# Weight conversions of 512 rows cut into pieces of 128 rows, and two PSUM banks exchanged

## Chip, cores and metric

One Trainium2 chip, 8 cores. Each core runs the same program on its own batch element of 2048 tokens, with no exchange between cores. The metric is the device time in microseconds of the slowest core.

## What is computed

A transformer block with attention and a dense mixture of experts in parallel. D = 2048, 16 heads of 128, E = 8 experts, all of which are computed for every token.

```python
def attn(x, Wq, bq, Wk, bk, Wv, bv, Wo, bo):     # causal, 16 heads
    q, k, v = x @ Wq.T + bq, x @ Wk.T + bk, x @ Wv.T + bv
    ...
    return y @ Wo.T + bo

def ffn(x, ...):
    logits = x @ router_w + router_b
    # full_w: softmax weights of the top 2 experts, 0 for the others
    h = einsum('td,edf->etf', x, expert_w) + expert_b[:, None, :]
    combined = einsum('etf,te->tf', silu(h), full_w)
    y = x + (combined @ proj_w + proj_b)
    return norm_w * (y / sqrt(mean(y * y) + 1e-6))

xn = layernorm(x)
out = x + attn(xn, ...) + ffn(xn, ...)
```

All inputs are f32. `expert_w` is 8 x 2048 x 2048, each of `Wq`, `Wk`, `Wv`, `Wo` and `proj_w` (`pw` in the kernel) is 2048 x 2048.

## The kernel before

The program is written as a list of operations with named reads and writes. Each engine runs its operations in the order in which they stand in the list; a helper works out the semaphore waits. A DMA is issued by SyncE (`SYNC`) or GpSimd (`GPSIMD`), and the engine that issues it waits, in its own order, for what the DMA needs. Semaphores in the set `CLOSED` (line 84), `d_pwc` and `d_qkc` among them, are waited for at their final count: a reader of any part waits for all DMAs on them. All matrix products are recorded by `mm` (line 243 in the profile), all DMAs by `dma` (line 248).

The stages, in order:

1. Layer norm of x, 16 tiles of 128 tokens, transposed into `xnT` (bf16, kept in SBUF), and the router, up to about 297 us.
2. *First expert stage*, half 0 of the tokens (8 tiles, `hf = 0`), lines 434 to 509. Over experts `e_i` (8) and chunks `fc` of 512 columns (4): 32 blocks. In a block the 2048 rows of contraction come in four quarters `dq`: GpSimd loads 512 x 512 f32 of `ew` and casts to bf16 into a slot of `wring`, a ring of three, and TensorE does 32 matmuls with it, over the 8 token tiles, into the 8 banks `pbk0` to `pbk7`. The last quarter goes tile by tile, with a bias matmul from `ebr`, a silu on the scalar engine (line 492) and a weighted addition into `comb` on the vector engine (line 504).
3. *First projection stage*, in two halves `q` of 4 tiles. The f32 tile `comb` is transposed by TensorE, four 128 x 128 pieces to a bank, in turn in banks 6 and 7 (`pkc`, line 517); bank 6 is copied to `cT` by the vector engine, bank 7 by the scalar engine. Then `cT` is multiplied with `pw` in bf16, loaded by SyncE from the DRAM tensor `pwb` (line 546), chunk c = 0 and 2 in banks 0 to 3, c = 1 and 3 in banks 4 to 7. The sum with the normalized input is formed at line 582, the RMS norm and the residual at lines 595 to 622, with x loaded a second time by GpSimd (`xcst`).
4. Second expert stage and second projection stage, the same for half 1 (`hf = 1`).
5. Attention, over pairs of heads. SyncE loads 128 rows of `Wq`, `Wk` and `Wv` in bf16 from the DRAM tensor `wqk` (line 690). Then the output projection with `Wo` (line 753).

`pwb` and `wqk` are filled during the expert stages by DMAs from GpSimd that read f32 from DRAM and write bf16 to DRAM. They wait for nothing. Each converts 512 rows of 2048 (4 MB read, 2 MB written). The four of `pw` are issued at the start of experts 2 to 5 of half 0 (line 438), the sixteen of `Wq`, `Wk`, `Wv`, `Wo` in pairs at the start of experts 6 and 7 of half 0 and 0 to 5 of half 1 (line 447). In GpSimd's program they stand behind the last weight load of the block before, and ahead of the `ebr` load (line 454) and the first weight load (line 461) of the next.

Of the kernel before, what the change touches and what calls it, by code (L numbers as in the profile page):

```python
# [162 lines left out]
def build_program(cfg, phases='ABPCD'):  # L163
# [269 lines left out]

    for hf in range(2):
        for e_i in range(E):
            if hf == 0 and 2 <= e_i < 6:
                pc = e_i - 2
                dma(GPSIMD, dpwb[pc * (D // 4):(pc + 1) * (D // 4), :],
                    dpw[pc * (D // 4):(pc + 1) * (D // 4), :], "d_pwc",
                    (), [("pwb", pc)])  # L440
            bidx = hf * E + e_i
            for cc in range(2):
                pc = (bidx - 6) * 2 + cc
                if 0 <= pc < 16:
                    w4, ch = pc // 4, pc % 4
                    dW4 = [dWq, dWk, dWv, dWo][w4]
                    dma(GPSIMD,
                        dwqk[w4 * D + ch * (D // 4):
                             w4 * D + (ch + 1) * (D // 4), :],
                        dW4[ch * (D // 4):(ch + 1) * (D // 4), :], "d_qkc",  # L450
                        (), [("wqk", pc)])
            for fc in range(n_fc):
                esl = (e_i * n_fc + fc) % 2
                dma(GPSIMD, ebr[esl][:],
                    deb[0:1, e_i * D + fc * 512: e_i * D + (fc + 1) * 512],
                    f"d_eb{esl}", (), [("ebr", esl)])
                for dq in range(n_dt // 4):
                    sl = next_wslot()
                    src = dew[e_i, dq * 512:(dq + 1) * 512,
                              fc * 512:(fc + 1) * 512]  # L460
                    dma(GPSIMD,
                        wring[sl].ap().rearrange("p (u f) -> p u f", u=4),
                        src.rearrange("(u p) f -> p u f", p=128),
                        f"d_w{sl}", (), [("wsl", sl)])
                    last = dq == n_dt // 4 - 1
                    if not last:
                        for u in range(4):
                            j = dq * 4 + u
                            for il in range(n_th):
                                tt = hf * n_th + il  # L470
                                mm(pbk[il][:, 0:512],
                                   xnT_j(j)[:, tt * 128:(tt + 1) * 128],
                                   wring[sl][:, u * 512:(u + 1) * 512],
                                   j == 0, False,
                                   [("xnT", tt, j // 4), ("wsl", sl)],
                                   [("pk", il)])
                        continue
                    for il in range(n_th):
                        tt = hf * n_th + il
                        for u in range(4):  # L480
                            j = dq * 4 + u
                            mm(pbk[il][:, 0:512],
                               xnT_j(j)[:, tt * 128:(tt + 1) * 128],
                               wring[sl][:, u * 512:(u + 1) * 512],
                               j == 0, False,
                               [("xnT", tt, j // 4), ("wsl", sl)],
                               [("pk", il)])
                        mm(pbk[il][:, 0:512], ones_bf[:], ebr[esl][:],
                           False, True, [("onesb",), ("ebr", esl)],
                           [("pk", il)])  # L490
                        ssl = il % 2
                        sop(lambda e, il=il, ssl=ssl: e.activation(  # L492
                                silu_sb[ssl][:], pbk[il][:, 0:512], AF.Silu),
                            [("pk", il)], [("silu", ssl)])
                        co = comb[:, il * D + fc * 512:
                                  il * D + (fc + 1) * 512]
                        wcol = fullw[:, tt * E + e_i: tt * E + e_i + 1]
                        if e_i == 0:
                            def f_ac(e, co=co, wcol=wcol, ssl=ssl):
                                return e.tensor_scalar_mul(co, silu_sb[ssl][:],  # L500
                                                           wcol)
                        else:
                            def f_ac(e, co=co, wcol=wcol, ssl=ssl):
                                return e.scalar_tensor_tensor(  # L504
                                    co, silu_sb[ssl][:], wcol, co,
                                    ALU.mult, ALU.add)
                        vop(f_ac, [("silu", ssl), ("fullw", tt),
                                   ("comb", il, fc)],
                            [("comb", il, fc)])
# [3 lines left out]
        for q in range(n_q):  # L513
            for iq in range(n_tq):
                il = q * n_tq + iq
                for jg in range(n_dt // 4):
                    pkc = 6 + (jg % 2)
                    for u in range(4):
                        j = jg * 4 + u
                        mm(pbk[pkc][:, u * 128:(u + 1) * 128],  # L520
                           comb[:, il * D + j * 128: il * D + (j + 1) * 128],
                           sIf[:], True, True,
                           [("comb", il, (j * 128) // 512), ("If",)],
                           [("pk", pkc)])
                    def f_ev(e, iq=iq, jg=jg, pkc=pkc):
                        srcp = pbk[pkc].ap().rearrange("p (u f) -> p u f", u=4)
                        dstp = cT.ap().rearrange("p (j t) -> p j t", j=n_dt)[
                            :, jg * 4:(jg + 1) * 4, iq * 128:(iq + 1) * 128]
                        if hasattr(e, "tensor_copy"):
                            return e.tensor_copy(dstp, srcp)  # L530
                        return e.copy(dstp, srcp)
                    if jg % 2 == 0:
                        vop(f_ev, [("pk", pkc)], [("cT", iq, jg)])
                    else:
                        sch.add(SCALAR, f_ev, reads=[("pk", pkc)],
                                writes=[("cT", iq, jg)])
            for c in range(n_fc):
                cb = (c % 2) * 4
                cursl = None
                for fj in range(n_dt):  # L540
                    if fj % 4 == 0:
                        cursl = next_wslot()
                        srcw = dpwb[(fj // 4) * 512:(fj // 4 + 1) * 512,
                                    c * 512:(c + 1) * 512]
                        fq = fj // 4
                        dma(SYNC,
                            wring[cursl].ap().rearrange("p (u f) -> p u f", u=4),
                            srcw.rearrange("(u p) f -> p u f", p=128),
                            f"d_v{cursl}",
                            [("pwb", (fq * 512) // (D // 4)),  # L550
                             ("pwb", min(3, ((fq + 1) * 512 - 1) // (D // 4)))],
                            [("wsl", cursl)])
                    for iq in range(n_tq):
                        mm(pbk[cb + iq][:, 0:512],
                           cT[:, fj * n_tq * 128 + iq * 128:
                              fj * n_tq * 128 + (iq + 1) * 128],
                           wring[cursl][:, (fj % 4) * 512:(fj % 4 + 1) * 512],
                           fj == 0, False,
                           [("cT", iq, fj // 4), ("wsl", cursl)],
                           [("pk", cb + iq)])  # L560
# [120 lines left out]
    for hp in range(NH // 2):  # L681
        for hh in range(2):
            h = 2 * hp + hh
            o = hh * S
            for w, (dst, dk) in enumerate([(QT, "QT"), (KT, "KT"),
                                           (VT, "VT")]):
                sl = next_wslot()
                wrow = h * 128
                pc0 = w * 4 + (wrow // (D // 4))
                dma(SYNC, wring[sl][:, 0:D],  # L690
                    dwqk[w * D + wrow: w * D + wrow + 128, :],
                    f"d_v{sl}", [("wqk", pc0)], [("wsl", sl)])
                for jg in range(n_dt // 4):
                    pk7 = 6 + (jg % 2)
                    for u in range(4):
# [49 lines left out]
        if hp == NH // 2 - 1 and "D" in phases:  # L745
# [3 lines left out]
            sch.handoff([("WoT", jj) for jj in range(n_dt)], XNT_ALL)  # L749
            for rb in range(n_dt):  # L750
                sl = next_wslot()
                pc0 = 12 + (rb * 128) // (D // 4)
                dma(SYNC, wring[sl][:, 0:D],
                    dwqk[3 * D + rb * 128: 3 * D + rb * 128 + 128, :],
                    f"d_v{sl}", [("wqk", pc0)], [("wsl", sl)])
                for jg in range(n_dt // 4):
                    pkw = 6 + (jg % 2)
                    for u in range(4):
# [186 lines left out]
```

How the kernel before makes its waits and increments, by code:

```python
            def emit(eng):  # L124
                for op in streams[engname]:
                    for (s, cnt) in op["waits"]:
                        eng.wait_ge(sems[s], cnt)
                    if op["drain"]:
                        eng.drain()
                    inst = op["fn"](eng)
                    if op["sem"] is not None:
                        inst.then_inc(sems[op["sem"]],
                                      16 if op["dma_sem"] else 1)
                if engname == SYNC:
                    for nm in sorted(final_counts):
                        if nm.startswith(("d_out", "d_o2")):
                            eng.wait_ge(sems[nm], final_counts[nm])
```

## Time and profile before

| | us |
|---|---|
| runs before the change | 5140.81 and 5148.22, median 5144.52 |
| the profiled execution, its own time | 5147.97 |
| its span on the slowest core (core 2) | 5146.4 |
| spans of cores 0 to 7 | 5104.1, 5144.0, 5146.4, 5102.1, 5105.1, 5143.3, 5137.6, 5107.0 |
| mean granted TensorE clock, cores 0 to 7 | 0.920 to 0.925 |

| engine of core 2 | busy us | share |
|---|---|---|
| TensorE matmuls | 4208.5 | 82% |
| vector engine | 1166.0 | 23% |
| scalar engine | 1007.5 | 20% |
| GpSimd | 307.7 | 6% |

The profile is one execution. PE is TensorE, PEld its weight load, DVE the vector engine, ACT the scalar engine, POOL GpSimd, SP SyncE. In brackets behind an instruction stand the idle time before it on its engine and what ended it. The granted clock is a share of full speed.

### The profile page before, as it was taken

The page shows a single profiled execution, that of the slowest core. Times are in us where ns is not written, and L with a number is a line of the kernel's source. Part 1 is how long each engine was busy: PE and PEld are TensorE (multiplying, and loading weights), DVE is VectorE, ACT ScalarE, POOL GpSimd, SP SyncE. Part 2 cuts the span into 40 slices and gives each one's busy share as a digit, 9 for nine tenths or more (in the row PEclk, how much of TensorE's full clock was granted, in tenths as well). Part 3 has the DMA queues.
Part 4 walks back from the last instruction along what each step waited for, and adds up shares of the span by engine and source line. Part 5 has one row for each costly group of instructions (what it writes and reads, how often), then busy time and mean ns, then how long its engine had stood idle before and what let it go on. Part 6 is the DMA issues. An engine that isn't in the chain of part 4 may idle for free.

```text
span 5146.4 us, 52189 instructions; the slowest of 8 cores (5102.1 to 5146.4 us)
## 1 busy us (share of the span) xinstructions
PE 4208.5 (82%) x18262; PEld 1738.8 (34%) x18602; DVE 1166.0 (23%) x1883; ACT 1007.5 (20%) x1781; POOL 307.7 (6%) x479
## 2 busy tenths in 40 slices
PE   1289999988952999999997558888888888887988
PEld 1134333333430333333443323323333232333233
DVE  4521111111222111111112231212122121215111
ACT  4411111111221111111112204040321404030400
POOL 0001011110011111110110100000000000000000
PEclk9999999999976999999998779898999989897999
DMA  4134655566456656655454520000000000001033
GB/s 96 50 50 67 81 79 81 82 90 90 100 138 126 98 88 90 90 83 92 68 71 111 136 80 9 25 5 21 13 13 17 9 25 5 21 13 66 25 115 123
DMA packets 222385, 339.64 MB, mean 66 GB/s; under 512 B 15618, under 2 KB 188082, under 8 KB 216754
## 3 DMA queue, kind: packets, MB, share of 16 engines
q0 software_dynamic: 155408, 201.47, 26.7%
q1 hardware_dynamic: 66722, 134.82, 8.3%
q8 instruction: 154, 2.52, 0.2%
q14 instruction: 101, 0.83, 0.1%
HBM read 487.34 MB, written 75.50 MB: 109 GB/s over the span
## 4 chain that ended last, share of the span: by engine, by line
PE 72%; DMA 11%; DVE 5%; DVEq 4%; issue 3%; ACT 3%; ACTq 1%; SPq 0%; POOL 0%; POOLq 0%
PE pbk L243 72%; DMA wring<-ew 6%; DVEq L129 4%; DMA xcst<-x 3%; DMA prt<-out 2%; ACT xnstg L372 1%; DVE wTst L700 1%; DVE WoT L767 1%; ACTq L129 1%; ACT rrow L821 1%; DVE pstg L622 1%; ACT rrow L824 0%; DVE finst L874 0%; DVE Vh L741 0%; DVE xnT L389 0%
## 5 line engine op out<-in xcount | busy, mean ns | idle before, releaser
L243 PE MATMUL pbk<-wring,xnT 128*128 128x512 bf16 x8018 | 1871.6, 384 | 220.8 <-DMA wring<-ew 206.9
L243 PEld LDWEIGHTS pbk<-wring,xnT 128*128 128x128 bf16 x8192 | 766.4, 98 | 1194.6 <-issue 364.6
L243 PE MATMUL pbk<-xnT,wTst 128*128 128x512 bf16 x3000 | 742.5, 411 | 5.6 <-issue 2.3
L504 DVE SCALAR_TENSOR_TENSOR comb<-silu,fullw,comb 128x512 f32<-128x512 bf16 x448 | 336.6, 751 | 1533.0 <-ACT silu L492 1531.0
L492 ACT ACTIVATE silu<-pbk 128x512 bf16<-128x512 f32 x512 | 305.6, 597 | 1766.4 <-PE pbk L243 1732.8
L799 ACT ACTIVATE PTs<-pbk 128x512 bf16<-128x512 f32 x640 | 382.1, 597 | 1332.4 <-PE pbk L243 1153.5
L243 PEld LDWEIGHTS pbk<-xnT,wTst 128*128 128x128 bf16 x3072 | 319.2, 105 | 412.9 <-issue 108.6
L248 POOL DMA_DIRECT2D wring<-ew x256 | 192.3, 752 | 2139.7 <-PE pbk L243 2139.7
L243 PE MATMUL pbk<-sIb,wring 128*128 128x128 bf16 x1024 | 118.0, 258 | 222.7 <-DVE wTst L700 125.4
L243 PE MATMUL pbk<-WoT,catT 128*128 128x512 bf16 x1002 | 237.3, 390 | 31.9 <-DVE finst L874 29.9
L243 PE MATMUL pbk<-PTs,onescol 128*1 128x512 bf16 x640 | 247.0, 386 | 4.8 <-issue 2.3
L243 PE MATMUL pbk<-PTs,Vh 128*128 128x512 bf16 x615 | 248.2, 404 | 0.0
L243 PE MATMUL pbk<-QT,KT 128*128 128x512 bf16 x617 | 229.9, 429 | 3.8 <-ACT PTs L799 1.8
L243 PE MATMUL pbk<-wring,cT 128*128 128x512 bf16 x1000 | 221.2, 380 | 1.7 <-issue 0.6
L243 PE MATMUL pbk<-ebr,ones_bf 1*128 1x512 bf16 x516 | 199.5, 387 | 13.3 <-DMA ebr<-nw 10.2
L829 DVE COPY rbcs<-pbk 128x512 f32<-128x512 f32 x64 | 44.3, 692 | 672.3 <-PE pbk L243 669.7
L243 PE MATMUL pbk<-sIb,xnstg 128*128 128x128 bf16 x256 | 34.9, 303 | 174.1 <-ACT xnstg L372 165.7
L243 PE MATMUL pbk<-sIf,comb 128*128 128x128 f32 x512 | 73.2, 302 | 119.3 <-DVE cT L530 105.1
L243 PEld LDWEIGHTS pbk<-sIb,wring 128*128 128x128 bf16 x1024 | 76.2, 111 | 272.2 <-issue 264.7
L243 PEld LDWEIGHTS pbk<-WoT,catT 128*128 128x128 bf16 x1024 | 97.1, 100 | 157.4 <-issue 56.3
L243 PEld LDWEIGHTS pbk<-wring,cT 128*128 128x128 bf16 x1024 | 99.0, 98 | 122.5 <-issue 5.5
L700 DVE CAST wTst<-pbk 128x512 bf16<-128x512 f32 x192 | 132.8, 692 | 26.4 <-PE pbk L243 9.0
(100 smaller groups left out, 1754.9 us busy)
## 6 DMA issues: line engine op xcount, KB each, us to landing
wring<-ew POOLq DMA_DIRECT2D x256, 512.0 KB, 5.9
wring<-pwb SPq DMA_DIRECT2D x64, 512.0 KB, 4.5
wring<-wqk SPq DMA_DIRECT2D x64, 512.0 KB, 3.3
xcst<-x POOLq DMA_DIRECT2D x64, 256.0 KB, 4.3
out<-pstg SPq DMA_DIRECT2D x64, 256.0 KB, 3.2
prt<-out SPq DMA_DIRECT2D x16, 1024.0 KB, 7.0
out<-finst SPq DMA_DIRECT2D x16, 1024.0 KB, 4.8
xst<-x SPq DMA_DIRECT2D x32, 256.0 KB, 4.4
```

The lines of the kernel that those rows point to most:

```text
L129: eng.drain()
L243: return eng.matmul(b, l, r, start=st, stop=sp)
L248: return e.dma_start(out=o, in_=i)
L372: return e.activation(xnstg[0][:, cch * 512:(cch + 1) * 512], slab[:, cch * 512:(cch + 1) * 512], AF.Identity, bias=bmu_c[:, i:i + 1], sca ...
L492: sop(lambda e, il=il, ssl=ssl: e.activation(silu_sb[ssl][:], pbk[il][:, 0:512], AF.Silu), [("pk", il)], [("silu", ssl)])
L504: return e.scalar_tensor_tensor(co, silu_sb[ssl][:], wcol, co, ALU.mult, ALU.add)
L622: return e.tensor_add(pstg[ps][:], t2s[:, t2 * 512:(t2 + 1) * 512], xcst[xs][:, 0:512])
L700: vop(lambda e, jg=jg, pk7=pk7: e.tensor_copy(wTst[jg % 4][:], pbk[pk7][:, 0:512]), [("pk", pk7)], [("wTst", jg % 4)])
L767: return e.tensor_copy(dstp, srcp)
L799: return e.activation(PTs[ptsl][:], pbk[stb][:, 0:512], AF.Exp)
L821: return e.activation(rs, pbk[sb][0:1, 0:512], AF.Ln)
L829: return e.tensor_copy(rbcs[hh][:], pbk[sb][:, 0:512])
```

## The change

Three loops are changed. The conversions are cut into DMAs of 128 rows (1 MB read, 0.5 MB written), and tied to the running number of the block, `bidx` (0 to 63 over both halves): the 16 of `pw` go out one per block in blocks 2 to 17, the 64 of `Wq`, `Wk`, `Wv`, `Wo` two per block in blocks 18 to 49. The keys of their readers are renamed to the new pieces. The transposes of `comb` use banks 0 and 1 in place of 6 and 7.

```diff
     for hf in range(2):
         for e_i in range(E):
-            if hf == 0 and 2 <= e_i < 6:
-                pc = e_i - 2
-                dma(GPSIMD, dpwb[pc * (D // 4):(pc + 1) * (D // 4), :],
-                    dpw[pc * (D // 4):(pc + 1) * (D // 4), :], "d_pwc",
-                    (), [("pwb", pc)])
-            bidx = hf * E + e_i
-            for cc in range(2):
-                pc = (bidx - 6) * 2 + cc
-                if 0 <= pc < 16:
-                    w4, ch = pc // 4, pc % 4
-                    dW4 = [dWq, dWk, dWv, dWo][w4]
-                    dma(GPSIMD,
-                        dwqk[w4 * D + ch * (D // 4):
-                             w4 * D + (ch + 1) * (D // 4), :],
-                        dW4[ch * (D // 4):(ch + 1) * (D // 4), :], "d_qkc",
-                        (), [("wqk", pc)])
             for fc in range(n_fc):
+                bidx = (hf * E + e_i) * n_fc + fc
+                if 2 <= bidx < 2 + n_dt:
+                    pr = bidx - 2
+                    dma(GPSIMD, dpwb[pr * 128:(pr + 1) * 128, :],
+                        dpw[pr * 128:(pr + 1) * 128, :], "d_pwc",
+                        (), [("pwbp", pr)])
+                qbase = (bidx - (2 + n_dt)) * 2
+                for qpc in (qbase, qbase + 1):
+                    if 0 <= qpc < 4 * n_dt:
+                        dma(GPSIMD,
+                            dwqk[qpc * 128:(qpc + 1) * 128, :],
+                            [dWq, dWk, dWv, dWo][qpc // n_dt][
+                                (qpc % n_dt) * 128:(qpc % n_dt + 1) * 128, :],
+                            "d_qkc", (), [("wqkp", qpc)])
                 esl = (e_i * n_fc + fc) % 2
@@
                 for jg in range(n_dt // 4):
-                    pkc = 6 + (jg % 2)
+                    pkc = jg % 2
@@
                             f"d_v{cursl}",
-                            [("pwb", (fq * 512) // (D // 4)),
-                             ("pwb", min(3, ((fq + 1) * 512 - 1) // (D // 4)))],
+                            [("pwbp", fq * 4 + u2) for u2 in range(4)],
                             [("wsl", cursl)])
@@
                 wrow = h * 128
-                pc0 = w * 4 + (wrow // (D // 4))
                 dma(SYNC, wring[sl][:, 0:D],
                     dwqk[w * D + wrow: w * D + wrow + 128, :],
-                    f"d_v{sl}", [("wqk", pc0)], [("wsl", sl)])
+                    f"d_v{sl}", [("wqkp", w * n_dt + h)], [("wsl", sl)])
@@
                 sl = next_wslot()
-                pc0 = 12 + (rb * 128) // (D // 4)
                 dma(SYNC, wring[sl][:, 0:D],
                     dwqk[3 * D + rb * 128: 3 * D + rb * 128 + 128, :],
-                    f"d_v{sl}", [("wqk", pc0)], [("wsl", sl)])
+                    f"d_v{sl}", [("wqkp", 3 * n_dt + rb)], [("wsl", sl)])
```

## Rows read from the trace of the kernel before

**Rows 1.** The page, its head.
```profile
span 5146.4 us, 52189 instructions; the slowest of 8 cores (5102.1 to 5146.4 us)
```

**Rows 2.** Waits, whole span: engine, line, releaser, us in total, times, longest.
```profile
PE pbk L243 <- DMA wring<-ew: 206.9, 12, 100.6
```

**Rows 3.** Waits of TensorE, 280 to 1400 us and 1670 to 2720 us.
```profile
PE pbk L243 <- DMA wring<-ew: 57.9, 6, 19.1
...
PE pbk L243 <- DMA wring<-ew: 48.4, 5, 9.9
```

**Rows 4.** Timeline of GpSimd, first weight loads of blocks: start, us, what.
```profile
300.66 0.77 POOL L248 DMA_DIRECT2D wring<-ew  x1 [5.66 <-PE pbk L243]
...
1301.07 0.77 POOL L248 DMA_DIRECT2D wring<-ew  x1 [5.66 <-PE pbk L243]
...
1679.14 0.77 POOL L248 DMA_DIRECT2D wring<-ew  x1 [5.65 <-PE pbk L243]
...
2392.74 0.77 POOL L248 DMA_DIRECT2D wring<-ew  x1 [5.66 <-PE pbk L243]
...
2671.86 0.77 POOL L248 DMA_DIRECT2D wring<-ew  x1 [5.66 <-PE pbk L243]
```

**Rows 5.** The shortest stall: its stretch (PEclk, DMA share, GB/s last), GpSimd's timeline.
```profile
900.00:950.00 50.00, 47.92 (x206) 19.81 (x207) 7.64 (x11) 5.89 (x10) 6.04 (x9) 0.97 0.75 106
...
915.50 0.78 POOL L248 DMA_DIRECT2D wring<-ew  x1 [5.15 <-PE pbk L243]
...
950.13 0.77 POOL L248 DMA_DIRECT2D wring<-ew  x1 [5.95 <-PE pbk L243]
```

**Rows 6.** First conversion: GpSimd's timeline; in 500:560 TensorE's wait, `pwb` and `wring` landing.
```profile
510.85 0.74 POOL L248 DMA_DIRECT2D wring<-ew  x1 [5.67 <-PE pbk L243]
511.58 0.53 POOL L248 DMA_DIRECT2D pwb<-pw  x1
...
517.77 0.78 POOL L248 DMA_DIRECT2D wring<-ew  x1 [5.15 <-PE pbk L243]
...
PE pbk L243 <- DMA wring<-ew: 7.0, 1, 7.0
...
DMA to landing us min/median/max: 25.8/25.8/25.8
...
DMA to landing us min/median/max: 5.4/8.8/23.3
```

**Rows 7.** First pair, 1030:1090 us: TensorE's wait, landing of the two `wqk` conversions.
```profile
PE pbk L243 <- DMA wring<-ew: 19.1, 1, 19.1
...
DMA to landing us min/median/max: 25.1/31.0/36.9
```

**Rows 8.** Last pair, 2300:2360 us: TensorE's wait, landing of the two `wqk` conversions.
```profile
PE pbk L243 <- DMA wring<-ew: 9.9, 1, 9.9
...
DMA to landing us min/median/max: 16.6/23.0/29.3
```

**Rows 9.** Second expert stage's start: GpSimd's timeline; landing of `wqk`, then of `wring`.
```profile
1627.06 1.05 POOL L248 DMA_DIRECT2D wqk<-Wk  x2
...
1628.57 2.32 POOL L248 DMA_DIRECT2D wring<-ew  x3
...
DMA to landing us min/median/max: 18.1/24.6/31.2
...
DMA to landing us min/median/max: 33.3/35.1/36.8
```

**Rows 10.** Timeline of the first projection stage, transposes and copies.
```profile
1365.60 0.59 ACT L531 CAST cT<-pbk 128x512 bf16<-128x512 f32 x1 [1.49 <-PE pbk L243]
...
1430.58 2.05 PE L243 MATMUL pbk<-sIf,comb 128*128 128x128 f32 x8 [5.64 <-DVE comb L582]
...
1485.55 16.41 PE L243 MATMUL pbk<-sIf,comb 128*128 128x128 f32 x112 [50.27 <-DVE cT L530]
```

## The prediction

> **What bounds the kernel now.** I read the span first, then the waits, then the GpSimd queue in order of time. All durations are of core 2, the slowest: 5146.4 us [rows 1]. In the two expert stages (297 to 1349 us and 1665 to 2719 us) TensorE works almost without a break, except where it waits for an expert weight load, `wring<-ew`: 206.9 us in twelve waits, one of them 100.6 us [rows 2]. Six waits, 57.9 us, lie in the first expert stage and five, 48.4 us, in the second [rows 3]; the twelfth, the long one, stands before the second stage. Each of the eleven comes right behind a conversion (`pw`) or a pair of them (`Wq` to `Wo`).
>
> A stall costs more than its wait. Take the load of the first quarter of each block (a block is one expert and 512 columns). Nine undisturbed blocks run from 2392.74 to 2671.86 us, 279.12 / 9 = 31.02 us each. From block 1 to block 31 of the first stage (300.66 to 1301.07) 1000.41 us go by instead of 30 x 31.02 = 930.6: 69.8 us are lost. In the second (1679.14 to 2671.86) it is 992.72 us: 62.1 us lost [rows 4]. That is 11.9 and 13.7 us above the waits, about 2 us for each stall. TensorE comes back from one at a lower clock: around the shortest, 1.9 us, the mean granted clock of 50 us is 0.97, some 3 us at 1.2 instead of 2.4 GHz, and from 915.50 to 950.13 us 34.63 us pass, 1.7 us more than 31.02 + 1.9 [rows 5].
>
> **Why a conversion stalls TensorE.** The first one is the cleanest. GpSimd issues a block's last load at 510.85, the 512-row conversion `pwb<-pw` at 511.58, and the next block's first load at 517.77, when its slot in the ring of three comes free. The conversion lands after 25.8 us (537.4), the load after 23.3 us (541.1), 3.7 us behind it, and TensorE has waited 7.0 us [rows 6]. So the load was due at 534.1, 22.5 us after the conversion's issue. The load stands behind the conversion in the queue.
>
> **The change part by part.** (1) *Conversions in quarters.* 4 + 16 DMAs of 512 rows become 16 + 64 of 128 rows: one per block in blocks 2 to 17 (`pw`), two per block in blocks 18 to 49 (`Wq` to `Wo`). The bytes are the same. They keep their place, between one block's last load and the next block's `ebr` and first load. GpSimd has 60 more issues of 0.53 us, 32 us in all, never more than two in a place where it otherwise waits 5.15 us for a ring slot [rows 6]: I cost them at nothing. At the start of the second stage, where that cover is missing, they stay two issues, as before.
>
> What does a quarter cost in the queue? From above: the load ahead of the conversion was issued at 510.85, and no load of this window landed in under 5.4 us, so the conversion had the queue to itself from 516.3 at the earliest to 537.4: 21.1 us, 5.3 us a quarter [rows 6]. From below: of a pair issued 0.52 us apart in the first stage, the second landed 36.9 - 25.1 + 0.5 = 12.3 us after the first, 3.1 us a quarter [rows 7]; in the second stage 29.3 - 16.6 + 0.5 = 13.2 us, 3.3 us [rows 8]. I take 5.3, because the single conversion is nearest to a short queue. Two pieces then end 4.7 + 10.6 = 15.3 us after their issue and the load 3.7 us later, at 19.0 us: 3.5 us ahead of the 22.5. One piece leaves 8.8 us. In the second stage the load was 9.9 us late behind eight quarters; six quarters less, at 3.3 us, put it 9.9 us early [rows 8]. So all eleven stalls go: **-131.9 us** (69.8 + 62.1). No backlog builds up from block to block: even behind eight quarters each place shows one wait and no second.
>
> (2) *Start of the second expert stage.* Here nothing hides the queue. TensorE has run dry; GpSimd gets here only after the last `xcst` load, issues the pair of `Wk` at 1627.06 and three weight loads from 1628.57 on. The pair lands 18.1 and 31.2 us after its issues, at 1645.2 and 1658.8; the first weight load takes 33.3 us, to 1661.9 [rows 9]. Now two quarters stand there instead of eight. A quarter is between 3.4 us (13.6 / 4, the second DMA) and 4.0 us (31.7 / 8, all of it); I take 3.5. Gain 6 x 3.5 = **-21 us** (20 to 24); the load lands some 12 us after its issue.
>
> (3) *Readers still wait for the last conversion of each kind*, one closed semaphore for `pw` and one for the other four. `pw` is done after block 17, its readers start after block 31; the others end at block 49 of 64. No cost: 14 blocks lie between.
>
> (4) *Transposes of `comb` in banks 0 and 1 instead of 6 and 7.* It removes a wait of 5.6 us before the transposes of the second half (1430.58). But TensorE does two groups there and then waits 50.3 us for the vector engine's copy, `cT`, which stands in that engine's program behind the whole normalization of the first half [rows 10]. The 5.6 us are added to the 50.3: nothing gained; 12 us for both stages if that were wrong. At the other end a wait is added: the projection's second matmul needs bank 1, and the scalar engine is busy copying it from 1365.60 for 0.59 us [rows 10], when the projection has just started. At most 0.6 us, four times: **+2 us**.
>
> Sum: 131.9 + 21 - 2 = 151 us. The profiled execution took 5147.97 us, so 4997; the median of the runs is 3.5 us lower. I say **4996 us**. The cores are 5102.1 to 5146.4 us apart [rows 1]; what the faster ones have ahead is in part that they stall less, so they gain less, and the spread should shrink.
>
> **The rule that speaks against it.** Twenty long DMAs become eighty short ones. The shortest landing of a 512 KB load, 5.4 us, holds whatever does not depend on size [rows 6]; but three loads issued 0.77 us apart take 33.3, 35.1 and 36.8 us, so they land about 2.5 us apart [rows 9]: that part overlaps in this queue. The Trainium skill, "DMA: Bandwidth & Descriptors", section "Anatomy of one DMA", gives every DMA a fixed 2.0 us, and its "Rules for kernel authors" ask for 1 MiB or more in one. By it, as an estimate, sixty more DMAs are 120 us more of transfer. This is the second rival, with its own price from rows.
>
> **Rivals.**
> - *Small stalls remain.* If most of a conversion's time is a fixed start and the slope is 3.1 us a quarter, two pieces instead of four bring the load 6.2 us earlier where 7.0 are needed: 0.8 us late. With the 1.7 us that followed the shortest stall, a block with two pieces costs 2.5 us. In the 14 such blocks of the first stage: 35 us, 5032. In all 32: 80 us, 5077. For it: the pair of rows 7 was 19.1 us late, and six quarters at 3.1 are only 18.5. Against it: in the second stage 9.9 us are to spare.
> - *Slower than before: every piece keeps its fixed part, one after the other.* A piece then holds the queue for 5.3 + 5.4 = 10.7 us, two end at 4.7 + 21.4 = 26.1, the load lands at 29.8, 7.3 us late in each of 32 blocks, 2 us behind each: 298 us, 4997 + 298 = 5295. It decides from 2.7 us late on (32 x 4.7 = 150), a piece of 8.4 us. Against it: the 2.5 us apart above.
> - *Part comes back in the projection stages.* Cores that stalled differently are less far apart afterwards, reach these stages together, and their `xcst` loads may take longer. Price: 10 to 20 us, 5007 to 5017, a bound by the 44 us between the cores, of which this could be no more than half.
>
> **How the numbers follow.** All stalls gone 0.72; small stalls 0.16; projection longer 0.07; slower 0.05. A measurement of this kernel tells about 2% (103 us) from no change. Below 5042 lie the first, the third and the one-stage half of the small stalls: 0.85. Within 2%: 0.11. Slower by over 2%: 0.04. The range goes down by the 12 us of the bank move, the dearest quarter at the stage's start and a few us of the other cores to 4975, and up to the small stalls of one stage, 5040.
>
> **What would show it.** In the changed profile TensorE waits for `wring<-ew` only before the second stage, near 80 us instead of 100.6; pieces land in 6 to 12 us; first loads of blocks are 31.0 us apart throughout; the wait for `cT` is near 56 us and the one for `comb` is gone. I am wrong if waits of 1 to 3 us for `wring<-ew` stand in blocks 18 to 49, or if a lone piece lands later than 15 us after its issue.

## Result and the profile after

The changed kernel took 4997.65 to 5012.59 us (five executions, the profiled one among them), and the ratio to the kernel before is **0.9719, 95% interval 0.9684 to 0.9753**: 2.8% faster. In seven of the eleven timed executions of the changed kernel, and by their times in five of the ten of the kernel before, the cores of a die ran at a lower granted clock (0.81 to 0.92 instead of 0.93); the ratio and the times below leave them out. The medians over all timed executions are 5179.39 us against 5270.84 us, 91 us apart.

The profiled execution took 4997.65 us, its spans are 4981.2 to 4996.1 us. The head of its page, and TensorE's waits that have a counterpart before:

```profile
span 4996.1 us, 52589 instructions; the slowest of 8 cores (4981.2 to 4996.1 us)
```

```profile
PE pbk L243 <- DVE cT L528: 125.9, 4, 62.6
...
PE pbk L243 <- DMA wring<-ew: 78.9, 1, 78.9
PE pbk L243 <- DMA wring<-wqk: 69.7, 1, 69.7
...
PE pbk L243 <- ACT cT L529: 1.6, 4, 0.4
```

The wait for `wring<-ew` was 206.9 us in twelve [rows 2]; the eleven of [rows 3] are gone, and the one before the second expert stage is left. The slowest core is now core 0. GpSimd's timeline at the same places as [rows 4], first weight load of blocks 1, 31, 32, 33 and 63:

```profile
302.32 0.77 POOL L248 DMA_DIRECT2D wring<-ew  x1 [5.66 <-PE pbk L243]
...
1232.74 0.77 POOL L248 DMA_DIRECT2D wring<-ew  x1 [4.69 <-PE pbk L243]
...
1559.49 2.39 POOL L248 DMA_DIRECT2D wring<-ew  x3
...
1594.17 0.77 POOL L248 DMA_DIRECT2D wring<-ew  x1 [4.68 <-PE pbk L243]
...
2524.56 0.77 POOL L248 DMA_DIRECT2D wring<-ew  x1 [5.65 <-PE pbk L243]
```

These rows divide the span into five stretches, here with the gain in each (the slowest core before, core 2, against the slowest after, core 0):

| stretch | before | after | gain |
|---|---|---|---|
| start to block 1 | 300.66 | 302.32 | -1.7 |
| block 1 to 31 | 1000.41 | 930.42 | 70.0 |
| block 31 to 32 (with the projection) | 327.50 | 326.75 | 0.8 |
| block 32 to 33 | 50.57 | 34.68 | 15.9 |
| block 33 to 63 | 992.72 | 930.39 | 62.3 |
| block 63 to the end | 2474.54 | 2471.54 | 3.0 |
| sum (spans 5146.4 and 4996.1) | | | 150.3 |

930.4 us is 30 times 31.01 us: both expert stages run without a loss. How close that was to a loss is seen in the landings. In the changed kernel, `wring` in 350:800 us (one piece a block for most of it), in 860:1250 us (two pieces, first stage) and in 1600:2120 us (two pieces, second stage), then the pieces themselves, `wqk` in 300:1300 us:

```profile
DMA to landing us min/median/max: 5.4/7.3/8.0
...
DMA to landing us min/median/max: 5.4/8.7/13.8
...
DMA to landing us min/median/max: 5.4/7.1/9.2
...
DMA to landing us min/median/max: 11.7/14.4/17.0
```

The longest are the first loads of blocks, 13.8 us with two pieces ahead. They were due 16.3 us after their issue (534.1 - 517.8 of [rows 6]). So 2.5 us were left in the first stage and 7 us in the second on this core; the tightest core, core 3, has a landing of 15.0 us in 860:1250 and so 1.3 us to spare.

### The profile page after: what moved, and what is told of

Same layout as the page of the kernel before. It is cut to its first block, busy times and chain, and to the rows that moved or that the text cites. A ratio compares the mean times of both kernels' runs of the same rounds, so it can differ in the third digit from the quotient of the medians.

```text
span 4996.1 us, 52589 instructions; the slowest of 8 cores (4981.2 to 4996.1 us)
## 1 busy us (share of the span) xinstructions
PE 4206.9 (84%) x18602; PEld 1729.1 (35%) x18602; DVE 1166.5 (23%) x1883; ACT 1007.5 (20%) x1781; POOL 337.6 (7%) x539
## 4 chain that ended last, share of the span: by engine, by line
PE 78%; DMA 6%; DVE 6%; DVEq 5%; ACT 3%; issue 3%; ACTq 1%; SPq 0%; POOL 0%; POOLq 0%
PE pbk L243 78%; DVEq L129 4%; DMA xcst<-x 3%; DMA prt<-out 2%; ACT xnstg L372 1%; DVE wTst L696 1%; DVE WoT L762 1%; ACT rrow L816 1%; ACTq L129 1%; DVE pstg L619 1%; ACT rrow L819 0%; DVE finst L869 0%; DVE Vh L737 0%; DVE xnT L389 0%; DMA wring<-ew 0%
## 5 line engine op out<-in xcount | busy, mean ns | idle before, releaser
L243 PE MATMUL pbk<-wring,xnT 128*128 128x512 bf16 x8192 | 1862.2, 381 | 80.7 <-DMA wring<-ew 78.9
```

Of the source, the lines that this page charges most:

```text
L243: return eng.matmul(b, l, r, start=st, stop=sp)
```

## Experiments

The theory to be tested, called Q in the expectations: what stalls TensorE is how much conversion stands in GpSimd's queue ahead of a block's first weight load (TensorE is due to need it 16.3 us after its issue); with too much ahead the load lands later than that. Its rivals: that the size of the single DMA matters (S, F), that the banks carry part of the gain (B), that the start of the second stage is slow for another reason (P). The change consists of three steps, a cut, a spread and an exchange of banks; the first four runs do one of them alone or leave one out. In all of them but the one with the banks alone the starting point is the changed kernel. Where an edit below fills `CONV`, it lists for each block the kind, the first 128-row piece and the number of pieces in one DMA; the loop that issues these DMAs, where the changed kernel issues its own, is left out.

### Cut, but not spread

```diff
+    for k in range(16):
+        CONV.setdefault(8 + 4 * (k // 4), []).append(("pw", k, 1))
+    for k in range(64):
+        CONV.setdefault(24 + 4 * (k // 8), []).append(("qk", k, 1))
```

> Quarters of 128 rows as in the changed kernel, but at the places of the kernel before: four in a row where it had one conversion, eight where it had a pair. Theory Q (what counts is how much conversion stands in the queue ahead of a block's first load): the stalls come back in full, waits of TensorE for wring<-ew of about 7 us behind four pieces and 10 to 19 us behind eight, twelve waits of about 200 us in total, time within 1% of the kernel before (ratio 0.99 to 1.01). Rival S (the size of a single DMA counts, since short ones let the weight loads through): few or no stalls, ratio 0.97.

Measured: ratio 1.0019 (0.9979 to 1.0059). Twelve waits, 203.0 us. At the first conversion, now four pieces: GpSimd's timeline, TensorE's wait and the landings of `wring` and `pwb` in 500:560 us.

```profile
511.66 1.99 POOL L248 DMA_DIRECT2D pwb<-pw  x4
...
517.84 0.77 POOL L248 DMA_DIRECT2D wring<-ew  x1 [3.70 <-PE pbk L243]
```

```profile
PE pbk L243 <- DMA wring<-ew: 7.1, 1, 7.1
...
DMA to landing us min/median/max: 5.6/8.8/23.3
...
DMA to landing us min/median/max: 12.6/19.1/24.7
```

7.1 us against 7.0, and the same 23.3 us for the load [rows 6]; at the first pair 18.5 us against 19.1 [rows 7]. The cut alone does nothing that shows in the time. S falls in the form that short DMAs let the loads through: the load behind four pieces waits as long as behind one whole.

### Spread, but not cut

```diff
+    for k in range(4):
+        CONV.setdefault(2 + 4 * k, []).append(("pw", 4 * k, 4))
+    for k in range(16):
+        CONV.setdefault(18 + 2 * k, []).append(("qk", 4 * k, 4))
```

> Whole conversions of 512 rows, never two together, spread over the same blocks as in the changed kernel: pw in blocks 2, 6, 10, 14, the sixteen others in every second block from 18 to 48. Theory Q: a single conversion is 1.9 to 7.0 us late in the first stage (eleven of them, 2 us of slow clock behind each), in the second stage 3.3 us a quarter puts the load about 3 us early, so hardly a stall there; the start of the second stage costs 7 us more than in the changed kernel. Together 50 to 95 us above the changed kernel, ratio 0.98 to 0.99. Rival S: every one of the twenty stalls, as single ones did before, 8 us each, ratio 1.00.

Measured: one execution, 5025.05 us, span 5023.5; with 5146.4 and 4996.1 us the spread of whole conversions is 122.9 of the 150.3 us. That is less time lost than Q expected. On the slowest core two stalls of 7.5 and 3.4 us are left in the first stage, at the first two `pw`; the other cores have one to four, 2.8 to 16.6 us in all, and none has one in the second stage. Landing of `pwb` in 300:400, then in 460:520, 580:640 and 700:760 us:

```profile
DMA to landing us min/median/max: 25.9/25.9/25.9
...
DMA to landing us min/median/max: 23.3/23.3/23.3
...
DMA to landing us min/median/max: 19.0/19.0/19.0
...
DMA to landing us min/median/max: 18.5/18.5/18.5
```

Only the first one takes the 25.8 us of [rows 6]; from the third to the end of this stage it is 17.2 to 19.5 us, and the load behind lands in 13.5 to 17.1 us, without a wait for it on this core. So the expectation was built on the dearest conversion. The rest, 27.4 us, is what the cut and the finer spread bring together. Between the same blocks as in the table above, 17.0 us of it are the two stalls with the slow clock behind them (947.4 us from block 1 to 31), 4.8 us the start of the second stage, where the load took 22.5 us instead of 18.3, and 5.0 us lie in the stretch with the projection, where the cores of one kernel differ by more than that; these 5.0 us can't be put down to the cut.

### Banks left out, and banks alone

```diff
-                    pkc = jg % 2
+                    pkc = 6 + (jg % 2)
```

> The changed kernel with the transposes of comb back in banks 6 and 7. Theory Q: the banks carry nothing. The wait for comb of 5.6 us comes back and the wait for cT gets shorter by the same, four waits of 0.4 us for cT of the scalar engine go; ratio 0.970 to 0.973, span within 5 us of the changed kernel's 4996. Rival B (the bank move is worth its 12.5 us of waits): span near 5008, ratio 0.974 to 0.975.

> The kernel before with the transposes of comb in banks 0 and 1, conversions untouched. Theory Q: no change, ratio 0.998 to 1.002; the waits for comb at line 582 go, the wait for cT grows by the same 6 us a stage. Rival B: 12 us faster, ratio 0.9975 or less.

The first of the two is the changed kernel with the edit above, the second the kernel before with the opposite edit. Measured: pieces with the old banks, executions of 4996.01 and 4993.21 us, span 4994.3 on the slowest core; banks alone, ratio 0.9994 (0.9978 to 1.0010). TensorE's waits of the kernel with the banks alone:

```profile
PE pbk L243 <- DVE cT L530: 122.3, 4, 62.3
...
PE pbk L243 <- ACT cT L531: 1.8, 5, 0.4
```

The 12.5 us for `comb` have gone and those for `cT` have grown from 105.1 to 122.3 us; in the kernel with the pieces alone they are back at 12.5 and 107.3. B falls. Four or five waits of 0.4 us for the scalar engine are new. Neither direction is to be seen in the time, and the 2 us that I set for it are smaller than what these runs resolve.

### Half as many DMAs

```diff
+    for k in range(8):
+        CONV.setdefault(2 + 2 * k, []).append(("pw", 2 * k, 2))
+    for k in range(32):
+        CONV.setdefault(18 + k, []).append(("qk", 2 * k, 2))
```

> Pieces of 256 rows: one of pw in every second block from 2 to 16, one of the others in each block from 18 to 49, so the same rows per block as in the changed kernel in half as many DMAs. Theory Q: the same queue, so the first load of a block lands within 1 us of the changed kernel's (at most 13.8 us in the first stage), no stall, ratio 0.970 to 0.974; four quarters' worth of pw in two blocks make no difference either. Rival F (each DMA carries a fixed part of 2 us or more in the queue): the first load lands 2 us or more earlier than in the changed kernel, and the wait before the second stage is 2 us or more below 79.

Measured: ratio 0.9741 (0.9699 to 0.9783), executions of 5001.22 and 5002.35 us. `wring` in 860:1250 us, then in 1600:2120 us:

```profile
DMA to landing us min/median/max: 6.2/8.5/13.8
...
DMA to landing us min/median/max: 5.4/7.2/8.6
```

13.8 us with one DMA of 256 rows as with two of 128. The first load of block 32 takes 18.3 us on the slowest core in both kernels, and over all cores 15.0 to 22.2 us against 12.7 to 18.3; the wait before the second stage is 78.5 us against 78.9. F falls: forty DMAs fewer bring no load earlier, and they don't show in the time. The Trainium skill ("DMA: Bandwidth & Descriptors", "Anatomy of one DMA") gives each DMA a fixed 2.0 us; added up one after the other they would have been 80 us, an estimate from the page's figure, and these traces show nothing of that kind.

### Four pieces a block

```diff
+    for k in range(16):
+        CONV.setdefault(2 + k, []).append(("pw", k, 1))
+    for k in range(64):
+        CONV.setdefault(18 + k // 4, []).append(("qk", k, 1))
```

> Four pieces of 128 rows per block of Wq to Wo in blocks 18 to 33, none after. Theory Q: the queue ahead of a first load is that of a single whole conversion, block after block. At the landings seen where whole conversions stood alone and the cores had drifted apart (17 to 19 us, the load behind at 14 to 15 us against 16.3 due) it just fits; at the first ones' 5.3 us a quarter it is 7 us late. So between 0 and 9 us for each of the 14 blocks of the first stage, and four pieces at the start of the second stage for 7 us: ratio 0.973 to 0.998, and waits for wring<-ew in several of these blocks. Rival S (short DMAs never stall the loads): ratio 0.972, no waits.

Measured: ratio 0.9842 (0.9762 to 0.9922). The slowest core waits ten times for `wring<-ew`, 111.6 us: 93.4 us before the second stage and nine times in blocks 18 to 31. The last three columns of the two stretches below are TensorE's clock, the DMA share and GB/s. First this kernel: its waits in 800:1320 us and the stretch 860:1100 us.

```profile
PE pbk L243 <- DMA wring<-ew: 18.2, 9, 6.2
```

```profile
860.00:1100.00 240.00, 229.47 (x1002) 93.83 (x1001) 42.06 (x56) 33.44 (x56) 41.87 (x70) 0.99 0.93 129
```

The changed kernel in the same stretch:

```profile
860.00:1100.00 240.00, 240.00 (x1053) 97.02 (x1051) 48.10 (x64) 38.21 (x64) 33.82 (x52) 1.00 0.78 104
```

At two pieces a block the DMA engines are busy for 0.78 of the time and TensorE for all of it; at four it is 0.93, and loads land up to 21.8 us after their issue. Pieces do stall the loads once there are enough of them. S is refuted from this side too. The busy share by itself does not tell when a load is late: over the whole first expert stage (297 to 1349 us) of the kernel before it is 0.57, with six stalls in it.

### The start of the second stage

```diff
+    for k in range(16):
+        CONV.setdefault(2 + k, []).append(("pw", k, 1))
+    for k in range(32):
+        b = 18 + k if k != 14 else 50
+        CONV.setdefault(b, []).extend([("qk", 2 * k, 1), ("qk", 2 * k + 1, 1)])
```

The two pieces of block 32 are issued in block 50. The same kernel was run in two sets; the profile read here is that of the second.

> The changed kernel with the two pieces of block 32, the first of the second expert stage, moved to block 50. Theory Q: at this start nothing hides them, and they take some 12 us there (load landing 18.3 us after its issue instead of about 6): the wait before the second stage goes from 79 to about 67 us, nothing else moves, span 11 to 12 us below the changed kernel's, ratio about 0.970. Rival P (the loads are slow there because all cores come at once, not because of the pieces): the load still takes 12 us or more, gain under 6 us.

> The kernel with the free start once more, for a profile without disturbance. Theory Q, with the curve that the runs so far give for the first load of block 32 (8 quarters ahead of it: 33.3 us, 4: 20.7 to 22.5 us, 2: 12.7 to 18.3 us): with none it lands in 6 to 9 us, the wait before the second stage is 62 to 70 us on the slowest core. Rival P: it lands in 12 us or more.

Measured: 4989.87 and 4991.55 us, ratio 0.9720 (0.9678 to 0.9761), and 4988.22 us in the second set. The ratio is that of the changed kernel, 0.9719, so the gain is read from the profile alone: the span is 4986.7 us, 9.4 us below the changed kernel's, where 11 to 12 were expected. TensorE's wait there:

```profile
PE pbk L243 <- DMA wring<-ew: 66.0, 1, 66.0
```

66.0 instead of 78.9 us, and block 32's first load lands 7.4 to 10.5 us after its issue on the eight cores. P falls. The first loads of block 32 by what stands ahead of them, in eight kernels:

| quarters ahead of it | kernel | us from issue to landing, slowest core (all cores) |
|---|---|---|
| 0 | free start | 8.1 (7.4 to 10.5) |
| 2, two DMAs | changed | 18.3 (12.7 to 18.3) |
| 2, two DMAs | changed, old banks | 18.3 (13.5 to 20.8) |
| 2, one DMA | 256 rows | 18.3 (15.0 to 22.2) |
| 4, one DMA | spread, not cut | 22.5 (20.7 to 22.5) |
| 4, four DMAs | four pieces a block | 26.5 (17.8 to 26.5) |
| 8, eight DMAs | cut, not spread | 29.9 (29.7 to 30.7) |
| 8, two DMAs | before | 33.3 (31.1 to 34.6) |

From nothing to the changed kernel's two quarters the slowest core's load comes 10.2 us later, and from there to the eight of the kernel before 15.0 us, 2.5 us a quarter. It is this bend that the prediction left out. The curve is rough: with four quarters ahead the landings lie between 17.8 and 26.5 us.

Theory Q speaks of GpSimd's queue. In this place the traces show that the delay is not confined to it. SyncE writes the results of the normalization (`out<-pstg`, 256 KB each) by DMAs of its own. In the kernel before, core 2, the landings of the fourteen that it issues in 1573:1627 us, then of the two in 1627:1640, beside the two conversions, and the stretch 1627:1660 (TensorE's clock, DMA share and GB/s last):

```profile
DMA to landing us min/median/max: 2.3/4.0/9.8
...
DMA to landing us min/median/max: 25.5/27.4/29.4
```

```profile
1627.00:1660.00 33.00, 0.00 (x0) 0.00 (x0) 2.14 (x3) 0.00 (x0) 3.89 (x7) 0.50 1.00 187
```

So the writes of another queue are held up as long as the weight load, and all 16 DMA engines are busy. Over the eight cores the last two writes take 23.1 to 29.4 us in the kernel before, 12.4 to 18.4 behind one whole conversion, 6.8 to 13.2 in the changed kernel and 6.2 to 9.4 with the free start. What counts is the conversion work outstanding when a load is issued. Whether a weight load issued from another queue would come earlier, no run tests; the writes speak against it.

### A version that beats both

The free start shows what the wait before the second stage hangs on: GpSimd gets to the weight loads only after the last `xcst` load. The weights of block 32 need nothing of the normalization. They are issued ahead of it, and the matmuls stand right behind the projection's:

```diff
+            ahead = hf == 0 and q == n_q - 1
+            if ahead:
+                for dq in range(3):
+                    hoisted[dq] = ew_load(0, 0, dq)
+                for dq in range(3):
+                    ew_mm(1, dq, hoisted[dq])
             for iq in range(n_tq):
@@
+                if ahead and iq == 2:
+                    hoisted[3] = ew_load(0, 0, 3)
```

`ew_load` issues one weight load and `ew_mm` the 32 matmuls on it; block 32's own loop no longer does either for its first three quarters. The conversions are those of the free start.

> As the kernel with the free start, and the weight loads of block 32 are issued ahead of the xcst loads of the normalization (three of them, the fourth after two of its four tiles), its matmuls right behind the projection's. TensorE then does this block, 31 us, during the wait before the second stage, and the wait for its first load is replaced by a wait until the banks are copied out and block 33's load has landed. Expected: 31 us less than the kernel with the free start, 40 to 44 us less than the changed kernel, ratio 0.963 to 0.966. If the normalization gets longer by the loads beside it, some 5 to 10 us of that are lost.

Measured: ratio 0.9682 (0.9659 to 0.9706), four executions of 4968.35 to 4975.83 us. The span is 4968.5 us, 18.2 below the free start's 4986.7; 31 were expected. Where the missing part lies, TensorE's waits show: 25.8 us for `ebr<-eb`, whose load I had left in its old place behind the `xcst` loads, and block 33's first load, which took 18.8 us behind two pieces.

In the next version both are moved (the edit is to the one just shown):

```diff
-                dma(GPSIMD, ebr[esl][:],
+                if bidx != E * n_fc:
+                    dma(GPSIMD, ebr[esl][:],
@@
+                dma(GPSIMD, ebr[0][:], deb[0:1, 0:512], "d_eb0", (),
+                    [("ebr", 0)])
                 for dq in range(3):
                     hoisted[dq] = ew_load(0, 0, dq)
@@
-        b = 18 + k if k != 14 else 50
+        b = 18 + k if k not in (14, 15) else 36 + k
```

> The hoisted kernel with its two remaining causes of delay taken away: the ebr load of block 32 goes out with the hoisted weight loads (TensorE waited 25.8 us for it), and the two pieces of block 33 move to block 51 (block 33's first load landed 18.8 us after its issue). Theory Q: block 32 is done before the normalization ends, block 33's first load lands in 6 to 9 us, 8 to 14 us less than the hoisted kernel: span near 4957, ratio 0.964 to 0.967. If the bank copies of block 32, which can start only when the scalar engine is through with the normalization, set the start of block 33, only 3 to 6 us of that are seen.

Measured: ratio 0.9655 (0.9611 to 0.9699), six executions of 4959.83 to 4973.81 us. The profiled span is 4969.4 us, not 4957. TensorE's waits of its slowest core in 1380:1640 us:

```profile
PE pbk L243 <- DVE cT L551: 60.6, 1, 60.6
PE pbk L243 <- ACT silu L513: 16.9, 1, 16.9
PE pbk L243 <- DMA wring<-ew: 10.1, 2, 8.1
```

The case at the end of the expectation holds on the slowest core. Block 33 now waits there for the scalar engine's `silu` of block 32, which stands behind the normalization in that engine's program (16.9 us). On five of the other cores the longest wait of this kind is for `wring<-ew`, 14.6 to 20.7 us. The median of the first hoisted kernel is 4971 us against 4990.7 for the free start in the same set of runs: the hoist is worth 0.4%, 18.2 us in the spans. Of the changed kernel the median is 5004.7 us, taken in another set; by the ratios, 0.9719 against 0.9682, the two steps together bring 0.4%, and the intervals overlap. The last step (4964 us, ratio 0.9655, span 0.9 us longer) is not told apart from none.

## Why the prediction was right, and where not

**The stalls (131.9 us).** Right in mechanism and size: 70.0 + 62.3 = 132.3 us. The load behind two pieces was to be 3.5 us ahead of its time in the first stage, and is 2.5 us ahead (1.3 on the tightest core); in the second I said 9.9, measured 7. The run that is cut but not spread shows that the DMA's size is not the cause but the amount of conversion ahead of the load; the one with four pieces a block shows that it fails again when that amount is large. That the load merely "stands behind the conversion in the queue" is too narrow: SyncE's writes, in another queue, are held up alike (25.5 and 29.4 us).

**The price of a quarter.** 5.3 us was near for the first stage and wrong as a constant. There the load behind two pieces landed 6.2 + 13.8 = 20.0 us after the first piece's issue where 19.0 were forecast, by the prediction's own sum 5.8 us a quarter; in the second stage 6.2 + 9.2 = 15.4 us, 3.5 us a quarter. The pieces themselves were to land in 6 to 12 us; in the first stage the pairs took 11.7 to 17.0. Where whole conversions are spread, they take 25.9 us in the first blocks and 17.2 to 19.5 us later in the same stage. That kernel, in one execution, brings 122.9 us of the 150.3. The prediction held the cut and the spread as one step and did not ask which of them pays; most of it is the spread, and the cut secures the rest.

**The start of the second stage (21 us).** The sign and place were right, the size was off. Issue to landing went from 33.3 to 18.3 us, a gain of 15.0 us (15.9 from block 32 to 33). The step that failed is "6 x 3.5": the six quarters taken away were the cheap end of the curve, 2.5 us each, and the two that stayed cost 10.2 us, not 7. The load landed after 18.3 us where I said some 12. The wait itself went from 100.6 to 78.9 us, near the 80 forecast, and that is luck: 15.0 of these 21.7 us are the load; for the other 6.7 TensorE runs dry closer to the load's issue (60.6 us ahead of it instead of 67.3), after waits for `comb` and `cT` in this stage that grew from 55.9 to 62.6 us.

**The banks (-2 us).** The 5.6 us of [rows 10] moved into the wait for `cT`, as forecast, but that wait is 62.6 us and not 56; what the other 6.7 us are is open. The kernel before itself has 54.2 + 5.6 = 59.8 us in its second projection stage, and the one with the old banks 54.9 + 5.6 = 60.5, so these waits differ by several us without any change of banks. The new waits are 0.4 us, four times. The time doesn't show any of it.

**No backlog, GpSimd's issues at nothing.** Right: 539 instructions instead of 479 there, and 930.4 us for thirty blocks.

**The rivals.** Small stalls: none in the changed kernel, on any core, with 1.3 us to spare on the tightest. Slower by a fixed part in series: it put the load 7.3 us late behind two pieces, and no load was late; the 256-row pieces show no such part either. Projection stages longer: from block 31 to 32 the slowest core is 0.8 us faster, and the mean of the eight cores is 324.7 us against 323.4. Core by core there is more: from the last weight load before the projection to the first one after, core 0 took 290.4 us before and 302.7 us after, core 2 303.4 and 298.8. Which core is the slow one changes; why, I have not tested.

**The sum.** 4997 for the profiled execution, measured 4997.65. The misses of 5 us at the stage start, of 3 us after block 63 and of the 2 us for the banks offset each other, so the hit is closer than the terms deserve. The number on record, 4996, does not follow from the text either: the median of the runs less 151 us is 4993.5. The five executions on which the ratio rests lie up to 17 us off it, inside 4975 to 5040.

**The step that failed.** The median over all executions, 5179.39 us, is outside that range. The step is the base of the sum: it takes 151 us off 5147.97 us, one execution, with 5140.81 and 5148.22 beside it, and puts at nothing that later executions of the same unchanged kernel may be longer. The ten timed beside the changed kernel, these two among them, took 5139.92 to 5712.25 us, median 5270.84, so the base was 123 us too low for that median. The eleven of the changed kernel took 5002.93 to 5581.25 us. With such a scatter the two medians differ by 91 us and not by 151: even from the right base the sum would have said 5120, 60 us too low. Why some executions are longer, no run here explains. The term that was off by its size is the start of the second stage, 21 us forecast and 15.0 to 15.9 measured; it is small beside this.

## What to carry to other kernels

Transfers with no deadline that share the DMA engines with loads that have one should be laid out by that deadline: take the time from the load's issue to its use, and put no more ahead of any one load than fits. Spreading does this; cutting alone did nothing here, but is what allows the spreading to be even. The price of what stands ahead has to be taken from the stage where the load stands: behind two pieces it was 12.9 to 13.8 us in the first expert stage and 8.1 to 9.2 us in the second. At a point where an engine has already run dry nothing hides such a transfer, so none belongs there.

## What the runs showed of the hardware

- A DRAM to DRAM conversion of 512 rows (4 MB f32 to 2 MB bf16), one at a time, landed after 25.9 us in the third block of the first stage and after 17.2 to 19.5 us from the third such DMA on (core 6 of the spread kernel). Counted from each core's own first instruction, the eight cores issue the first within 3.5 us and the third within 15 us. In the changed kernel, where no core stalls in the first stage, the load behind two pieces takes 12.9 to 13.8 us throughout that stage and 8.1 to 9.2 us in the second, which the cores enter up to 16 us apart (both core 0). That the cores hinder each other when they are in step would fit both, but no run separates it.
- A load's delay by what is ahead of it, at the start of the second stage: 10.2 us for the first two quarters, then 2.5 us each for the next six (slowest cores); single cores scatter by up to 9 us.
- Two DMAs of 128 rows and one of 256 delay the load behind them alike: 13.8 us at most in both on the slowest core of the first stage.
- A 256 KB write issued by SyncE beside two whole conversions issued by GpSimd took 23.1 to 29.4 us, those issued before the conversions 2.3 to 10.2 us: the delay crosses from one queue to the other. The DMA engines were busy for all of that stretch (1.00).
- With two pieces a block the DMA engines are busy 0.78 of the time and no load is late; with four, at 0.93, nine are. With whole conversions in bunches the share is only 0.57 and six are late.
